# Second MLP layer with fp32r half products for seven of 16 groups, and six zero products ahead of the first scores

## What was changed

For groups 3, 5, 7, 9, 11, 13 and 15, GpSimd rounds both halves of hid to fp32r (hid_hi), VectorE subtracts that from hid (hid_lo), and TensorE forms the product from six fp32r matmuls of 128x512 instead of two fp32 ones: for each half, high by high, high weights by low data, low weights by high data. GpSimd splits w2t into high and low once. VectorE makes the low halves of group g+2 right after the statistics of group g, in its program order; TensorE waits for both low halves of a split group before its first product. hid has six buffers instead of three. Apart from that, six zero products into bank S1 stand ahead of the scores of batch 0.

```diff
--- before.py
+++ after.py
@@ -38,7 +38,8 @@
 EPS = 1e-5
 WORK_A = 8468
 BUFS_B = 3
-WORK_B = BUFS_B * HID * T
+HID_BUFS = 6
+WORK_B = HID_BUFS * HID * T
 WORK_C = 5192
 MASKED = -1.0e30
 
@@ -336,7 +337,8 @@
 
         CLOCK_DRAIN, CLOCK_BN = 6, 10
 
-        CLOCK_GAPS = {("values", 0): (YB, 14), ("queries", 1): (YB, 4), ("attend", 0): (ZB, 4), ("anorm_t", 0): (ZB, 5),
+        CLOCK_GAPS = {("values", 0): (YB, 14), ("queries", 1): (YB, 4), ("scores", 0): (S1, 6),
+                      ("attend", 0): (ZB, 4), ("anorm_t", 0): (ZB, 5),
                       ("transpose", 3): (YB, 5), ("transpose", 5): (YB, 5)}
         Q_MOVES, K_MOVES = 4, 2 * HEADS
         HALF = D // 2
@@ -535,7 +537,25 @@
         work_b = ctx.enter_context(ExitStack())
         work = sb("work_b", [128, WORK_B], side="right", scope=work_b)
         spot[0] = 0
-        hid = carve(BUFS_B, HID, T)
+        hid = carve(HID_BUFS, HID, T)
+
+
+        SPLITS = [g for g in range(3, G) if g % 2]
+        SPLIT_BUFS = 3
+        hid_hi, hid_lo = (sb(f"hid_{part}", [128, SPLIT_BUFS, HID, T], F32R, side="right", scope=work_b)
+                          for part in ("hi", "lo"))
+        w2t_hi, w2t_lo = (sb(f"w2t_{part}", [128, HID, D], F32R, side="right", scope=work_b)
+                          for part in ("hi", "lo"))
+        w2_split, hid_hi_done, hid_low_done = map(sem, (
+            "w2_split", "hid_hi_done", "hid_low_done"))
+
+        def low_half(eng, g, k, done):
+
+            n = SPLITS.index(g)
+            need(eng, hid_hi_done, n * HID + k + 1)
+            eng.tensor_tensor(hid_lo[:, n % SPLIT_BUFS, k, :], hid[:, g % HID_BUFS, k, :],
+                              hid_hi[:, n % SPLIT_BUFS, k, :].bitcast(F32), ALU.subtract).then_inc(done, 1)
+
 
         lstm_w_loaded = sem("lstm_w_loaded")
         bn_eps, bn_rstd, bn_dve = sem("bn_eps"), sem("bn_rstd"), sem("bn_dve")
@@ -586,6 +606,9 @@
                     dve.tensor_scalar(wide0[:, cols], bank[g % BUFS_B][:], bn2p[:, 0:1], None, ALU.add)
                 dve.bn_stats(bn_stats2[:, ds(g, 1), :].rearrange("p a s -> p (a s)"), bank[g % BUFS_B][:]) \
                    .then_inc(y2_stat, 1)
+                if g + 2 in SPLITS:
+                    for k in range(HID):
+                        low_half(dve, g + 2, k, hid_low_done)
 
             turns(turn, 0, G)
 
@@ -596,15 +619,27 @@
 
         def second_layer_gpsimd(pool):
             bn_finish_pool(pool, MLP1, HID, 0)
+            pool.wait_ge(rest_loaded, 16 * REST_LOADS)
+            pool.tensor_copy(w2t_hi[:], w2t[:]).then_inc(w2_split, 1)
+            pool.wait_ge(w2_split, 1)
+            pool.tensor_tensor(w2t_lo[:], w2t[:], w2t_hi[:].bitcast(F32), ALU.subtract).then_inc(w2_split, 1)
+            for n, g in enumerate(SPLITS):
+                if n >= SPLIT_BUFS:
+
+                    need(pool, mlp_mm, SPLITS[n - SPLIT_BUFS] + 1)
+                for k in range(HID):
+                    need(pool, relu_done, g * HID + k + 1)
+                    pool.tensor_copy(hid_hi[:, n % SPLIT_BUFS, k, :], hid[:, g % HID_BUFS, k, :]) \
+                        .then_inc(hid_hi_done, 1)
 
         def second_layer_scalar(act):
             act.wait_ge(bn_dve, BN1_OPS)
 
             def turn(t):
                 g = t.group(0)
-                need(act, mlp_mm, g + 1 - BUFS_B)
+                need(act, mlp_mm, g + 1 - HID_BUFS)
                 for k in range(HID):
-                    act.activation(hid[:, g % BUFS_B, k, :], wide[k][:, ds(g * T, T)], ACT.Relu,
+                    act.activation(hid[:, g % HID_BUFS, k, :], wide[k][:, ds(g * T, T)], ACT.Relu,
                                    bias=bn_fin[:, k, 5:6], scale=bn_fin[:, k, 4:5]).then_inc(relu_done, 1)
 
             turns(turn, 0, G)
@@ -619,9 +654,18 @@
                 out = bank[p][:]
 
                 need(pe, y2_stat, g + 1 - BUFS_B)
-                for k in range(HID):
-                    need(pe, relu_done, g * HID + k + 1)
-                    mm = pe.matmul(out, w2t[:, k, :], hid[:, p, k, :], start=(k == 0), stop=(k == HID - 1))
+                if g in SPLITS:
+                    n = SPLITS.index(g)
+                    b = n % SPLIT_BUFS
+                    pe.wait_ge(w2_split, 2)
+                    need(pe, hid_low_done, (n + 1) * HID)
+                    terms = [(w, h, k) for k in range(HID) for w, h in ((w2t_hi, hid_hi), (w2t_hi, hid_lo), (w2t_lo, hid_hi))]
+                    for i, (w, h, k) in enumerate(terms):
+                        mm = pe.matmul(out, w[:, k, :], h[:, b, k, :], start=(i == 0), stop=(i == len(terms) - 1))
+                else:
+                    for k in range(HID):
+                        need(pe, relu_done, g * HID + k + 1)
+                        mm = pe.matmul(out, w2t[:, k, :], hid[:, g % HID_BUFS, k, :], start=(k == 0), stop=(k == HID - 1))
                 mm.then_inc(mlp_mm, 1)
 
             turns(turn, 0, G)
```

## The computation

```python
h = relu(batchnorm(x @ W1.T + b1, g1, be1))     # 8192 tokens, 256 hidden
out = h @ W2.T + b2                             # 128 outputs: the second MLP layer
out = batchnorm(out, g2, be2)                   # statistics over all 8192 tokens
x = layernorm(x + out.reshape(b, n, -1))
```

## Baseline

| | |
|---|---|
| time, median of 3 runs | 377.75 us (377.15 to 388.96) |
| profiled execution: its own time | 374.7 us |
| its span, slowest core (core 4) | 373.0 us |
| spans of the 8 cores | 368.5 to 373.0 us |
| mean granted TensorE clock: core 0, core 4, core 6 | 0.991, 0.996, 0.990 |
| busy in the span: PE, ACT, DVE, POOL | 93%, 81%, 79%, 59% |
| second MLP layer, core 4, first product to start of last | 277.5 to 304.6 us |
| first scores product, core 4 | 15.4 us |

### Profiler output for the unedited kernel

How to read it: one execution, slowest core, us unless ns; L and a number is a source line. 1 busy time by engine, 2 the same in 40 slices (tenths; PEclk the granted TensorE clock), 3 DMA queues, 4 the chain that set the end, 5 groups by cost and what they waited for, 6 DMA issues and landing times.

```text
span 373.0 us, 9472 instructions; the slowest of 8 cores (368.5 to 373.0 us)
## 1 busy us (share of the span) xinstructions
PE 347.7 (93%) x2818; PEld 293.8 (79%) x2818; DVE 295.6 (79%) x1422; ACT 301.7 (81%) x758; POOL 218.4 (59%) x348
## 2 busy tenths in 40 slices
PE   8788889999999999999999998899879997999993
PEld 3566768999999999998999987888734446779992
DVE  7478789889999999998999989887655346367665
ACT  2387888899999999999999989796759835577782
POOL 5337798888898988877889868788400003000002
PEclk9999999999999999999999999999999999999998
DMA  3869676262564553625636436000014000000001
GB/s 109 201 147 212 148 165 143 68 160 68 131 145 111 147 127 103 168 65 137 147 96 158 109 75 158 2 0 4 1 30 197 0 0 2 0 3 1 2 0 56
DMA packets 38276, 33.53 MB, mean 90 GB/s; under 512 B 4177, under 2 KB 29650, under 8 KB 38098
## 3 DMA queue, kind: packets, MB, share of 16 engines
q1 hardware_dynamic: 37346, 32.22, 34.9%
q10 hardware_dynamic: 880, 0.72, 0.8%
HBM read 11.43 MB, written 0.52 MB: 32 GB/s over the span
## 4 chain that ended last, share of the span: by engine, by line
PE 82%; ACT 5%; DVE 5%; issue 4%; DMA 1%; SPq 1%; POOL 1%; POOLq 0%; ACTq 0%; DVEq 0%
PE bank L1149 19%; PE bank L1176 10%; PE bank L1250 8%; PE bank L1185 8%; PE bank L624 7%; PE bank L818 7%; PE bank L1217 4%; PE bank L827 3%; PE bank L1289 3%; PE bank L95 3%; PE bank L1202 3%; PE bank L1199 2%; PE bank L796 2%; ACT work_a L1391 1%; ACT work_a L1383 1%
## 5 line engine op out<-in xcount | busy, mean ns | idle before, releaser
L1391 ACT ACTIVATE work_a<-work_a 128x128 f32<-128x128 f32 x256 | 81.8, 402 | 1.7 <-DVE work_a L1556 1.7
L1556 DVE CUSTOM_DVE_ANT_0 work_a<-bank,mask 128x128 f32<-128x128 f32 x256 | 58.2, 286 | 6.3 <-issue 6.3
L1176 PE MATMUL bank<-w_l,work_a 128*128 128x128 f32 x384 | 53.6, 278 | 0.0
L1176 PEld LDWEIGHTS bank<-w_l,work_a 128*128 128x128 f32 x384 | 49.3, 191 | 1.2 <-ACT work_a L1352 0.2
L1250 PE MATMUL bank<-k_head,q_pairs 128*128 128x256 f32 x256 | 43.5, 294 | 6.7 <-issue 5.1
L1346 ACT ACTIVATE probs_hi<-bank 128x512 f16<-128x512 f32 x64 | 38.5, 601 | 9.7 <-PE bank L1185 9.6
L1478 DVE SCALAR_TENSOR_TENSOR probs_lo<-bank,probs_hi 128x512 f16<-128x512 f32 x64 | 43.6, 681 | 1.1 <-ACT probs_hi L1346 1.0
L1250 PEld LDWEIGHTS bank<-k_head,q_pairs 128*128 128x128 f32 x256 | 35.5, 189 | 9.8 <-issue 7.3
L1185 PE MATMUL bank<-ident,work_a 128*128 128x128 f32 x256 | 39.0, 275 | 2.6 <-DVE probs_lo L1478 1.2
L1185 PEld LDWEIGHTS bank<-ident,work_a 128*128 128x128 f32 x256 | 29.7, 140 | 7.0 <-ACT work_a L1391 2.4
L1352 ACT COPY work_a<-bank 128x384 f32<-128x384 f32 x64 | 30.6, 477 | 5.5 <-PE bank L1149 4.7
(11 more groups left out here) (185 smaller groups left out, 1020.5 us busy)
## 6 DMA issues: line engine op xcount, KB each, us to landing
k_head<-k_parts SPq DMA_DIRECT2D x64, 128.0 KB, 2.6
q_pairs<-q_parts SPq DMA_DIRECT2D x62, 128.0 KB, 2.3
work_a<-in_xt SPq DMA_DIRECT2D x16, 256.0 KB, 3.5
work_a<-in_x SPq DMA_DIRECT2D x16, 256.0 KB, 3.4
k_head<-k_parts SPq DMA_DIRECT2D x60, 64.0 KB, 2.0
lstm_w<-in_lstm_w SPq DMA_DIRECT2D x1, 2048.0 KB, 7.6
out<-fin SPq DMA_DIRECT2D x2, 256.0 KB, 2.0
k_head<-k_parts ACTq DMA_DIRECT2D x4, 64.0 KB, 2.9
```

What stands on the lines that cost most here:

```text
L1176: mm = pe.matmul(z_bank(y)[:, b * D:(b + 1) * D], agg3[:, b % 2, k * N:(k + 1) * N], w_l1[:, k, :], start=(k == 0), stop=(k == 2))
L1391: e = act.activation(scores[:, b % 2, cols], scores[:, b % 2, cols], ACT.Exp, bias=neg_max[:, b % 2, h:h + 1], scale=-1.0)
L1556: op = dve.tensor_tensor_reduce(scores[:, b % 2, cols], (S0, S1)[b % 2][:, cols], mask[:], -1.0, 3.0e38, ALU.add, ALU.min, neg_max[:, b % ...
```

## On the chip

New time over old: 1.0163, so slower.

The changed kernel took 383.29 us (median of 4 runs) against 377.45 us before: ratio 1.0163, 95% interval 1.012 to 1.0205, which is 6.1 us slower. Each median includes one slow execution (388.96 and 392.68 us), which the ratio and the 6.1 us leave out. The profiled execution of the changed kernel took 383.28 us. Its spans by core are 376.1 to 381.0 us, against 368.5 to 373.0 before.

The account below looks back on a forecast made before the run. TensorE bounds the second MLP layer before; after, a loop through VectorE cancels its steady-state gain. The stage about 1.3 us longer, less 0.4 us for the clock, gives 0.9 us slower: 378.5 us, between 375.8 and 380.8.

Parts of the forecast that it names:

- the loop: Second MLP layer, between split groups: products 1.55 us, statistics 0.70, two subtractions of 0.63; 3.5 us for two groups.
- the zero products' effect on the time: Ahead of the first scores: they fill about 1.4 us of waiting for k_head; fuller clock afterwards counted as 0.4 us gained.
- may lengthen some subtractions: Second MLP layer: GpSimd and VectorE working in SBUF together may lengthen some subtractions; no size stated.
- its other terms for the stage: Second MLP layer: steady state gains nothing, about 1.2 us lost once at group 3, 0.3 us given back by group 15.
- its 1.3 us: Second MLP layer: the sum forecast for the whole stage, about 1.3 us longer.
- a wait of 1.2 us at the first split group: Group 3 waits for its ReLU, then GpSimd's rounding, 0.61 us, and one subtraction, 0.63: about 1.2 us lost once.
- ScalarE was not the bound: Second MLP layer before: ScalarE needs 23.5 us for all ReLUs, against 27.7 us of TensorE's fp32 instructions.
- a split group costs TensorE less: Second MLP layer: six fp32r products take 1.40 us, 0.33 us less a split group, 2.3 us for seven.

## Looking back

### Why the prediction was wrong

The prediction was 378.5 us, 0.9 us slower, at most 380.8; measured were 383.29 us, 6.1 us slower by the ratio. (0.9 us on top of its 377.75 us would be 378.65; that plays no part here.) It had the direction and, for the stage, the mechanism. It mis-sized the loop, left out a cost at the front of the stage, and had the zero products' effect on the time the wrong way round.

**Main cause of the slowdown.** VectorE makes the low halves for split group g+2 only after the statistics of group g, so TensorE's products, the statistics and the two subtractions run one after another, and two groups take 3.7 to 4.6 us, where TensorE's own work is 3.1 and two fp32 groups took 3.46. With nothing but VectorE's order turned round (subtractions first), two groups took 3.10 us, the stage 27.9 us instead of 31.8 to 34.2, and the kernel 1.0024 of the time before (interval 0.999 to 1.0059) instead of 1.0163: 5.2 of the 6.1 us. In these 5.2 us is also what the lower clock at the front of the stage had cost (below), since with the order turned that clock only filled a wait. So the parts named here overlap and do not add up to 6.1.

**The failed step: the loop's size.** The prediction saw this loop and put it at 3.5 us for two groups, so about as long as before, by adding durations of single instructions. The traces show 3.70 us where GpSimd is quiet: 1.66 us from the first of six products to the start of the statistics instead of 1.55 (the second product starts 0.31 us after the first, not 0.23), 0.62 from there to the first subtraction instead of 0.70, 1.28 for two subtractions instead of 1.26, and 0.14 to the next product, for which the sum had nothing. Over six rounds that is 1.2 us more. The prediction said that GpSimd and VectorE together "may lengthen some subtractions" and gave it next to no time: its other terms for the stage come to 1.1 or 1.2 of its 1.3 us. Beside a rounding of GpSimd the two subtractions took 1.69 us, and up to 2.14, so that rounds of 4.1 and up to 4.6 us appear. On two of the three cores at full clock the six rounds came to 23.4 us where 21 were forecast, which leaves 1.2 us for this lengthening (23.4 less six times 3.70); on the third they came to 22.6, which leaves 0.4. The Trainium skill, page "SBUF — State Buffer", section "SBUF: two separate sides", says that GpSimd shares a pair of SBUF ports with VectorE operations that have two SBUF inputs, and that whichever starts first holds it for the whole instruction. The traces agree in direction: 1.28 us for the pair of subtractions alone, 1.69 and 2.14 beside a rounding, and the pair of roundings 1.25 alone and up to 1.83 beside subtractions.

**A missing step: the front of the stage.** The prediction counted a wait of 1.2 us at the first split group; it was 1.43. It gave no time to GpSimd's split of w2t. That split runs beside the last small VectorE operations ahead of the ReLUs and stretched two of them from 0.16 to 0.33 and 0.58 us; each ended 0.01 or 0.02 us after the instruction of GpSimd beside it, so they lasted until that one was done. TensorE then idled 2.20 us instead of 1.60, and on five of eight cores the granted clock fell to 0.50, that is from 2.4 to 1.2 GHz, so that the first three groups took 7.08 us instead of 5.42. With the split moved ahead of the end of the batch norm both were gone on all eight cores, and the ratio was 1.0131 instead of 1.0163. By the traces 0.6 us of idle time and, on the cores with the lower clock, 1.5 us of longer stage (34.1 against 32.6) belong to this; in the time it was about 1.2 us, which the overlapping intervals do not show for certain. In all profiled executions the clock fell in this stage on 12 of 24 cores with 2.2 us of idle time, and on none of 32 with 1.6. Of the 24, it fell on 11 of the 16 that had run the six zero products earlier and on one of the 8 that had not; what decides it beside the idle time is open. The Trainium skill, page "TensorE: Matmul & The Clock Gate", section "What's actually happening", has two levels for this clock, 1.2 GHz when idle and 2.4 GHz when busy; here the stretches show just those, 0.50 and 1.00 of full speed, with mixed values only where a stretch spans a change.

**The zero products: right on the clock, wrong on the time.** They were forecast to fill a wait and to return 0.4 us. On all 40 profiled cores that had them the clock was 1.00 from 16 to 20 us, where without them it was 0.57 to 0.66 on 9 of 16; and alone they did not make the first scores later (15.7 us in the median core against 15.6). Yet alone they made the kernel 1.5 us slower (1.0040, interval 1.0017 to 1.0062). Taking them out of the changed kernel lowered the ratio from 1.0163 to 1.0133, with overlapping intervals. What the traces show is where: from 16 to 272 us TensorE was idle for 9.9 us on the mean of the cores against 8.9 without them, and in the changed kernel 10.5 against 9.3. The waits that grow are those ahead of the scores products, from 18 us on 2.9 us against 1.9, and in the changed kernel 3.6 against 2.6. In the program these products wait for transfers of queries and keys, but the traces name nothing that ended these waits, and why they grow is not settled: no run changed those transfers, and the two kernels without zero products, whose code up to there does the same work, differ by 0.7 us in them (1.9 and 2.6).

**The later start, in part open.** The stage starts 3.5 us later in the median core. Of this 0.6 us is the longer idle time ahead of the first product, and 1.3 us appeared with the zero products alone (275.4 against 274.1 us). The rest no run explains; within one execution the cores' starts lie 3 to 7 us apart.

**Right:** ScalarE was not the bound, a split group costs TensorE less (the stage fell to 27.9 us once VectorE's order was turned), much of that gain is eaten by the wait at the first split group, and the part behind the stage, to which the prediction gave no time, did not change (67 us before and after).

### To carry to other kernels

When work moves to an engine with much idle time, look for the cycle that its place in program order closes: follow product, statistics, conversion and next product once round, with hand-offs, and compare the round with what the bound engine needs. Do an operand's preparation ahead of the wait for the previous result, not behind it. Before putting work on GpSimd, see which VectorE instructions run at that moment on short critical chains; 0.6 us there came before a fall of the clock on five of eight cores.

### What was not expected of the hardware

Two VectorE operations on 128x2 elements took 0.33 and 0.58 us instead of 0.16 beside GpSimd's work on 128x256: they ended just after it did. Ahead of this stage an idle stretch of TensorE of 2.2 us was followed by a fall of the clock to 0.50 on 12 of 24 cores, one of 1.6 us on none of 32. And TensorE at full clock from 16 to 20 us instead of 0.6 did not bring the later stages forward: with the zero products alone the median first ReLU of the second MLP layer came at 275.4 us, against 274.1 before.
